# Splitting the channel mix of an RWKV stage into fp16 halves, with the gate's projection first

### What is the reference?

```python
# after the time mix:  x = x + (r * wkv) @ Wo.T        (called b_h1 in the kernel)
h  = ln(x)
hx = _shift(h)
xk = h * cmix_k + hx * (1 - cmix_k)
xr = h * cmix_r + hx * (1 - cmix_r)
kk = jnp.square(jax.nn.relu(xk @ Wck.T))               # [512 tokens, 2048]
out = x + jax.nn.sigmoid(xr @ Wcr.T) * (kk @ Wcv.T)    # back to [512 tokens, 512]
```

### What was edited?

Both operands of the hidden projection and of the last projection become pairs of fp16 values: an upper half (the value rounded to fp16) and a lower half (what is left of it). Each float32 product is replaced by three fp16 products into the same bank: upper x upper, upper x lower, lower x upper. The weights are scaled by 64 (`W_UP`) when they are split, in eight pieces of 128 x 2048; ScalarE makes the upper and VectorE the lower half. The gate's projection stays in float32, comes first, and is taken with one sigmoid; the addition of one and the reciprocal are gone. The hidden groups go through ringV: ScalarE writes the relu to one of four buffers, VectorE multiplies it by the bank (the square, scaled back), ScalarE makes the upper half and VectorE the lower. The last projection waits for each lower half by itself and no more for all 16 squares. The mix for the gate is made before the mix for the hidden projection. The diff is whole.

```diff
--- before.py
+++ after.py
@@ -214,7 +214,19 @@
         ar.take(3 * C * N)
         b_kk = arena[:, 3 * C * N:3 * C * N + 16 * N].rearrange("p (c n) -> p c n", c=16)
 
+        b_kk16 = hi_lo(flat(b_kk), 16)
+        b_wck16 = [hi_lo(v, C) for v in (flat(hT), arena[:, 11 * C * N:12 * C * N], arena[:, 12 * C * N:13 * C * N],
+                                         flat(b_wcr))]
+        b_mk16 = hi_lo(arena[:, 10 * C * N:11 * C * N], C)
+        b_wcv16 = [hi_lo(v, C) for v in (hn[:, 0:NT * D], *(wbuf[:, 1, 2048 * k:2048 * (k + 1)] for k in range(3)))]
+        b_sq = flat(b_mv).rearrange("p (k n) -> p k n", k=4)
         b_w, b_omk = stat(4), stat(20)
+
+        def b_weights(g):
+
+            if g < 4:
+                return slot(2, 0, 8192, c=C)[:, :, D * g:D * (g + 1)], b_wck16[g]
+            return slot(3, 2048 * (g - 4), 2048 * (g - 3), c=C), b_wcv16[g - 4]
 
         b_wkv = [arena[:, at:at + 8 * N].rearrange("p (k n) -> p k n", k=8)
                  for at in (9 * C * N, 11 * C * N, 0, 2 * C * N)]
@@ -383,7 +395,9 @@
         row_max, probs_made = sem("row_max"), sem("probs_made")
         stage_w_in = sem("stage_w_in")
         mix_half, mix_made, eps_made = sem("mix_half"), sem("mix_made"), sem("eps_made")
-        wkv_arg, wkv_exp, wkv_made, sq_made = sem("wkv_arg"), sem("wkv_exp"), sem("wkv_made"), sem("sq_made")
+        wkv_arg, wkv_exp, wkv_made = sem("wkv_arg"), sem("wkv_exp"), sem("wkv_made")
+        bw_hi, bw_split, mk_hi, mk_split = sem("bw_hi"), sem("bw_split"), sem("mk_hi"), sem("mk_split")
+        relued, sq_hi, sq_split = sem("relued"), sem("sq_hi"), sem("sq_split")
         gate_arg, gate_exp, oh_made = sem("gate_arg"), sem("gate_exp"), sem("oh_made")
         shifted = sem("shifted")
         moe_in_set, slots_made, rows_sent = sem("moe_in_set"), sem("slots_made"), sem("rows_sent")
@@ -657,21 +671,36 @@
                             ringV.fill(mm)
                 pe.drain().then_inc(slot_free, 1)
                 turn("B2", h_tok)
-                pe.wait_ge(slot_in[0], filled_at[2])
-                wck = slot(2, 0, 8192, c=C)
                 pe.wait_ge(mix_made, C * 4)
-                marks["kk"] = fillsS.n
-                square(ringS, wck, b_mk, outs=16)
+                pe.wait_ge(stage_w_in, 16)
+                for i in range(NT):
+                    to_rows(ringS, b_mv, b_wcr, i)
+                marks["rr"] = fillsS.n
+
+                def three(a, b):
+
+                    return [(a[0], b[0]), (a[0], b[1]), (a[1], b[0])]
+
+                marks["kk"] = fillsV.n
+                pe.wait_ge(mk_split, 1)
+                for f in range(16):
+                    pe.wait_ge(bw_split, f // 4 + 1)
+                    at = P * (f % 4)
+                    group(ringV, lambda k: ps[:, k, :],
+                          [m for c in range(C) for m in three([w[:, c, at:at + P] for w in b_wck16[f // 4]],
+                                                              [v[:, c, :] for v in b_mk16])])
                 pe.drain().then_inc(slot_free, 1)
-                pe.wait_ge(mix_made, C * 5)
-                pe.wait_ge(stage_w_in, 16)
-                pe.wait_ge(slot_in[1], filled_at[3])
-                wcv = slot(3, 0, 8192, c=16)
-                for i in range(NT):
-                    to_rows(ringS, b_mv, b_wcr, i)
-                pe.wait_ge(sq_made, 16)
-                for i in range(NT):
-                    to_rows(ringV, b_kk, wcv, i, ins=16)
+                for i in range(NT):
+                    bank = ringV.claim(pe)
+                    for f in range(16):
+                        if i == 0:
+                            pe.wait_ge(sq_split, f + 1)
+                            pe.wait_ge(bw_split, 4 + f // 4 + 1)
+                        for n, (a, w) in enumerate(three([v[:, f, P * i:P * (i + 1)] for v in b_kk16],
+                                                         [w[:, f % 4, :] for w in b_wcv16[f // 4]])):
+                            mm = nc.tensor.matmul(ps[:, bank, :], a, w, start=(f == 0 and n == 0),
+                                                  stop=(f == 15 and n == 2))
+                    ringV.fill(mm)
                 pe.drain().then_inc(slot_free, 1)
 
 
@@ -1171,12 +1200,46 @@
                         exps(n // 2 - 1)
                 exps(2)
                 exps(3)
+
+                def weights_upper(g):
+
+                    if g > 4:
+                        act.wait_ge(bw_split, g)
+                    src, (hi, _) = b_weights(g)
+                    nc.scalar.activation(hi, src, ACT.Copy, scale=W_UP).then_inc(bw_hi, 1)
+
+                def relu(f):
+
+                    act.wait_ge(ringV.filled, marks["kk"] + f + 1)
+                    if f >= 4:
+                        act.wait_ge(sq_split, f - 3)
+                    nc.scalar.activation(b_sq[:, f % 4, :], ps[:, ringV.banks[(marks["kk"] + f) % 4], :],
+                                         ACT.Relu).then_inc(relued, 1)
+
+                def square_upper(f):
+
+                    act.wait_ge(ringV.emptied, marks["kk"] + f + 1)
+                    nc.scalar.activation(b_kk16[0][:, f, :], b_sq[:, f % 4, :], ACT.Copy).then_inc(sq_hi, 1)
+
+                act.wait_ge(slot_in[0], filled_at[2])
+                weights_upper(0)
                 norm()
-                halves([("cmix_k", b_mk), ("cmix_r", b_mv)], "turn B2")
-                for f in range(16):
-                    from_bank(b_kk[:, f, :], whole, ACT.Relu)
-                for i in range(NT):
-                    from_bank(b_rr[:, i, :], whole, ACT.Exp, scale=-1.0)
+                halves([("cmix_r", b_mv), ("cmix_k", b_mk)], "turn B2")
+                act.wait_ge(mix_made, C * 5)
+                nc.scalar.activation(b_mk16[0], b_mk, ACT.Copy).then_inc(mk_hi, 1)
+                weights_upper(1)
+                for i in range(NT):
+                    from_bank(b_rr[:, i, :], whole, ACT.Sigmoid)
+                weights_upper(2)
+                weights_upper(3)
+                act.wait_ge(slot_in[1], filled_at[3])
+                for f in range(17):
+                    if f < 16:
+                        relu(f)
+                    if f:
+                        square_upper(f - 1)
+                    if f % 4 == 2:
+                        weights_upper(4 + f // 4)
 
             gates = [0]
 
@@ -1756,18 +1819,18 @@
                                      ALU.mult, ALU.add))
                 turned(b_xxT, "ln1")
 
-                def mixes(first, dsts):
+                def mixes(dsts):
 
                     own()
-                    for j, dst in enumerate(dsts):
+                    for j, dst in dsts:
                         for c in range(C):
                             halves_seen[0] += 1
                             dve.wait_ge(mix_half, halves_seen[0])
-                            k = 4 * (first + j) + c
+                            k = 4 * j + c
                             V.scalar_tensor_tensor(out=dst[:, c, S:], in0=b_xxT[:, c, 0:N - S], scalar=b_omk[:, k:k + 1],
                                                    in1=dst[:, c, S:], op0=ALU.mult, op1=ALU.add).then_inc(mix_made, 1)
 
-                mixes(0, (b_mk, b_mv, b_mr))
+                mixes(enumerate((b_mk, b_mv, b_mr)))
 
 
                 dve.wait_ge(wkv_exp, 1)
@@ -1825,22 +1888,50 @@
                 for step, c in ((exponents, 0), (exponents, 1), (sums, 0), (sums, 1),
                                 (exponents, 2), (exponents, 3), (sums, 2), (sums, 3)):
                     step(c)
+                def weights_lower(g):
+
+                    dve.wait_ge(bw_hi, g + 1)
+                    src, (hi, lo) = b_weights(g)
+                    V.scalar_tensor_tensor(out=lo, in0=src, scalar=W_UP, in1=hi, op0=ALU.mult,
+                                           op1=ALU.subtract).then_inc(bw_split, 1)
+
+                def squared(f):
+
+                    bank = ringV.take(dve)
+                    dve.wait_ge(relued, f + 1)
+                    ringV.empty(V.scalar_tensor_tensor(out=b_sq[:, f % 4, :], in0=ps[:, bank, :], scalar=1 / W_UP ** 2,
+                                                       in1=b_sq[:, f % 4, :], op0=ALU.mult, op1=ALU.mult))
+
+                def square_lower(f):
+
+                    dve.wait_ge(sq_hi, f + 1)
+                    V.tensor_tensor(b_kk16[1][:, f, :], b_sq[:, f % 4, :], b_kk16[0][:, f, :],
+                                    ALU.subtract).then_inc(sq_split, 1)
+
+                weights_lower(0)
                 for i in range(NT):
                     add_bank(b_h1, i)
                 norm(b_h1, h_tok, begun=True)
                 turned(b_xxT, "ln2")
-                mixes(3, (b_mk, b_mv))
-                for f in range(16):
-                    dve.wait_ge(ringS.emptied, marks["kk"] + f + 1)
-                    V.tensor_tensor(b_kk[:, f, :], b_kk[:, f, :], b_kk[:, f, :], ALU.mult).then_inc(sq_made, 1)
-                dve.wait_ge(ringS.emptied, marks["kk"] + 16 + NT)
```

(35 more changed lines are left out.)

### What did one profiled run look like?

How to read it: one execution, slowest core, us unless ns; L and a number is a source line. 1 busy time by engine, 2 the same in 40 slices (tenths; PEclk the granted TensorE clock), 3 DMA queues, 4 the chain that set the end, 5 groups by cost and what they waited for, 6 DMA issues and landing times.

```text
span 2392.3 us, 28637 instructions
## 1 busy us (share of the span) xinstructions
PE 2061.0 (86%) x11448; PEld 1189.2 (50%) x11448; DVE 1192.0 (50%) x2325; ACT 872.6 (36%) x1487; POOL 635.9 (27%) x268
## 2 busy tenths in 40 slices
PE   7989899898989996779889699499998957775996
PEld 3555455555555553334477477244444323234884
DVE  4545454645555466943454334412414769983111
ACT  3445444535344443311146356211122534431221
POOL 3253534526262520000000100000000059981001
PEclk9999999999999998889889899799999669896998
DMA  7020220202020104011269579556940000005885
GB/s 277 1 83 10 74 63 22 83 1 83 1 84 1 60 1 176 0 71 70 85 250 361 182 295 360 214 200 226 343 180 7 0 0 0 1 4 207 302 308 194
DMA packets 77444, 291.97 MB, mean 122 GB/s; under 512 B 6528, under 2 KB 37504, under 8 KB 64304
## 3 DMA queue, kind: packets, MB, share of 16 engines
q1 hardware_dynamic: 64496, 262.35, 29.8%
q10 hardware_dynamic: 10256, 19.40, 2.3%
q0 software_dynamic: 2560, 8.39, 1.0%
HBM read 275.18 MB, written 18.87 MB: 123 GB/s over the span
## 4 chain that ended last, share of the span: by engine, by line
PE 63%; DVE 9%; POOL 8%; issue 8%; ACT 7%; DMA 5%; SPq 1%; POOLq 0%; ACTq 0%; DVEq 0%
PE ps L445 38%; PE ps L715 11%; ACT arena L1070 3%; PE ps L852 2%; POOL arena L1451 2%; POOL arena L1462 2%; PE ps L535 2%; DMA wbuf<-in_ctxT 2%; PE ps L523 2%; PE ps L815 2%; POOL arena L1410 2%; DVE arena L1622 1%; PE ps L551 1%; DVE wbuf L1622 1%; POOL arena L1416 1%
## 5 line engine op out<-in xcount | busy, mean ns | idle before, releaser
L445 PE MATMUL ps<-arena,wbuf 128*128 128x400 f16 (+2 forms) x1920 | 451.8, 389 | 17.2 <-issue 15.0
L445 PE MATMUL ps<-wbuf,arena 128*128 128x512 f16 (+2 forms) x1528 | 403.7, 420 | 5.2 <-DVE arena L1622 4.5
L445 PEld LDWEIGHTS ps<-arena,wbuf 128*128 128x128 f16 (+1 forms) x1920 | 217.6, 117 | 230.9 <-issue 127.2
L715 PEld LDWEIGHTS ps<-arena,wbuf 128*128 128x128 f32 x2368 | 277.8, 197 | 16.4 <-issue 13.8
L715 PE MATMUL ps<-arena,wbuf 128*128 128x128 f32 x2368 | 278.9, 280 | 5.8 <-issue 5.8
L445 PEld LDWEIGHTS ps<-wbuf,arena 128*128 128x128 f16 (+2 forms) x1528 | 171.8, 116 | 213.6 <-issue 71.5
L1410 POOL TENSOR_TENSOR arena<-arena,cols 128x1601 f32<-128x1601 f32 x64 | 181.4, 2856 | 357.4 <-DVE small L1659 356.8
L1622 DVE SCALAR_TENSOR_TENSOR arena<-ps,arena 128x512 f16<-128x512 f32 (+2 forms) x236 | 140.3, 631 | 226.5 <-ACT arena L1023 226.5
L1000 ACT ACTIVATE arena<-ps 128x512 f32<-128x512 f32 x150 | 93.8, 635 | 383.3 <-PE ps L445 221.0
L1622 DVE SCALAR_TENSOR_TENSOR wbuf<-ps,wbuf 128x400 f16<-128x400 f32 (+3 forms) x256 | 138.3, 576 | 173.0 <-ACT wbuf L1023 172.2
L1023 ACT ACTIVATE wbuf<-ps 128x400 f16<-128x400 f32 (+3 forms) x256 | 121.7, 510 | 197.0 <-PE ps L445 193.3
(11 more groups left out here) (271 smaller groups left out, 2620.4 us busy)
## 6 DMA issues: line engine op xcount, KB each, us to landing
wbuf<-in_wC SPq DMA_DIRECT2D x20, 2052.0 KB, 7.7
wbuf<-in_wC SPq DMA_DIRECT2D x20, 2048.0 KB, 12.3
wbuf<-in_wF SPq DMA_DIRECT2D x15, 2048.0 KB, 8.1
wbuf<-in_ctx SPq DMA_DIRECT2D x48, 512.0 KB, 7.8
arena<-in_ctxT SPq DMA_DIRECT2D x24, 800.0 KB, 7.3
wbuf<-in_wF SPq DMA_DIRECT2D x15, 1024.0 KB, 8.0
wbuf<-in_wB SPq DMA_DIRECT2D x12, 1024.0 KB, 8.9
wbuf<-in_ctxT SPq DMA_DIRECT2D x14, 800.0 KB, 7.9
```

Source lines behind the costliest of these rows:

```text
L445: mm = nc.tensor.matmul(out(bank), a, b, start=(k == 0), stop=(k == len(pairs) - 1))
L715: mm = nc.tensor.matmul(ps[:, bank, P * f:P * (f + 1)], up[:, c, P * o:P * (o + 1)], c_xg[:, c, :], start=(c == 0), stop=(c == C - 1))
```

### What were the times without the change?

| | before |
|---|---|
| median of 3 runs | 2398.63 us (2393.15 to 2403.32) |
| profiled execution, its own time | 2394.07 us |
| its span in the trace | 2392.3 us |
| TensorE (PE) busy | 2061.0 us, 86% |
| VectorE (DVE) busy | 1192.0 us, 50% |
| ScalarE (ACT) busy | 872.6 us, 36% |
| GpSimd (POOL) busy | 635.9 us, 27% |
| mean granted TensorE clock | 0.919 |

### What did the forecast say?

TensorE was taken to bound the channel mix: 86.0 us of fp16 products plus 14.1 us for the gate make 100.1 against 126.8, so 2398.6 - 26.7 gives about 2372 us, between 2366 and 2383.

### Faster or slower?

Faster: a run takes 1.3% less time than it did.

| | before | changed |
|---|---|---|
| median, first comparison | 2397.86 us (4 executions) | 2364.62 us (4 executions, 2361.51 to 2366.72) |
| ratio, 95% interval | | 0.9867 (0.9851 to 0.9884) |
| span of the profiled execution | 2392.3 us | 2363.0 us |
| channel mix on TensorE, first gate or hidden product to last product | 126.8 us | 99.6 us |

The changed kernel is faster, and by more than was forecast: 33.2 us between the medians, 29.3 us between the two profiled spans, where 26.7 us were forecast for the channel mix. The stretch that the change touches is 27.1 us shorter.

What follows compares the result with a forecast made beforehand.

Steps and rivals of the forecast that it cites:

- The sum of products: Channel mix on TensorE: 384 fp16 products at 0.224 us plus 16 float32 gate products at 0.88, 100.1 us against 126.8.
- VectorE and ScalarE keep ahead: Hidden projection, per column of 128: VectorE needs 1.95 us, ScalarE 1.70, TensorE 2.7, so TensorE is not held up.
- a serial chain: Milder rival, hidden projection: relu, square, both halves and weight splits in series, 3.65 us a column, 2387 us; no own chance.
- a clock that falls in the hidden projection: Strongest rival: handoffs stall TensorE, its 192 products cost some 0.43 us each, 40 us more, 2411 us; slower: chance 0.03.
- the reciprocal and the exponential were hidden: Gate's sigmoid: the reciprocal that disappears was hidden behind TensorE; the prediction gave no size and did not name the exponential.
- The first weight split: Ahead of the hidden projection: the split's 2.29 us falls where VectorE waits 2.2 us for the output projection's first row.
- the base that the gain was taken from: Whole kernel: 2398.6 us as the time before the change, from which 26.7 us were taken.
- The allowance of 0 to 3 us for handoffs: Channel mix: 0 to 3 us allowed for handoffs between engines.

### Why was the prediction right in its mechanism and missed the time?

It was forecast that the kernel would get faster by 26.7 us, to 2372 us, between 2366 and 2383. The main cause of the measured gain is the one forecast: TensorE alone bounds the channel mix, and 128 float32 products of 0.862 us became 384 fp16 products of 0.217 us. Its stretch fell from 126.8 to 99.6 us, by 27.1, and with halves in one of the two projections alone the kernel gained 13.4 us, half of it. The time of 2364.62 us lay 1.4 us under the range all the same.

- **The sum of products: right within 0.5 us, by the luck of two errors that cancel.** The forecast took 0.88 us for a float32 product, an average over the whole stretch, and 14.1 us for the gate's 16. But the stretch starts with some 4.7 us at half clock (granted 0.50 for the first 4 us), which stay with whichever products come first; the gate's took 16.1 us. At full clock a float32 product costs 0.862 us: with the last projection left in float32 its 64 products took 55.19 us. The fp16 price of 0.224 us came from the next stage; here a row tile of 48 takes 10.36 us, 0.216 each (83.2 us for 384, with 41.6 for each projection, not 86.0). 16.1 + 83.2 + 0.3 of waiting is 99.6 against 100.1 forecast. The Trainium skill, "TensorE: Matmul & The Clock Gate", section "Wait — 56ns, not 53.3ns?", gives 215.7 ns for 512 columns at 2.4 GHz; the trace agrees with 0.216 us. "FP8 and Floating Point Precision", section "TensorE Precision Notes", in the Trainium skill says that a true float32 product is four passes; 0.862 / 0.2158 = 4.0 agrees, and three fp16 products for one of them leave three quarters.
- **That VectorE and ScalarE keep ahead: right, with less room than counted.** TensorE waited 0.3 us in 83 us. The forecast had 1.95 us for VectorE and 2.7 us for TensorE for each group of 128 hidden columns. With one of the three products left out the pair of engines became the bound at 2.09 us a group, since a relu queues behind a weight split on ScalarE; TensorE takes 2.59. The room is 0.5 us a group, not 0.75. The rivals of a serial chain at 3.65 us a group and of a clock that falls in the hidden projection did not come: the granted clock was 1.00 through both projections.
- **That the reciprocal and the exponential were hidden: right.** With only the order and the sigmoid changed, and so without them, TensorE's stretch was 127.9 against 126.8 us and the kernel was not faster (ratio 1.0008, 0.9995 to 1.0022; its median was 4.9 us the slower one). The first weight split, laid in VectorE's wait for the output projection, cost nothing either: the first row of that projection is taken 2.11 us after its first product before and 2.12 us after it now.
- **The step that failed: the base that the gain was taken from.** The forecast was 2398.63 - 26.7 = 2371.9 us, with the median of three executions of the kernel before, one of them of 2403 us, as if it were exact. It was high: the 22 executions of the kernel before in the two comparisons have a median of 2394.8 us and run from 2391.3 to 2405.7. From that base the same sum gives 2368.1 us, and the same 6 us to the quick side reach down to 2362, below the measured 2364.62. Of the 7.3 us between forecast and measurement the base makes 3.9 and the stretch (27.1 in place of 26.7) 0.4. Another 1.3 us is that the first four executions of the changed kernel happened to be on the quick side (2361.5 to 2366.7, the later six 2364.8 to 2372.9; all ten have 2365.9). The last 1.7 us stay open. The allowance of 0 to 3 us for handoffs, which widened the range on the slow side, measured 0.3.
- **What the spread goes with.** Of 18 executions of the kernel before, the two above 2400 us had a mean granted clock of 0.912 and 0.910; the other sixteen had 0.917 to 0.919 and took 2391.3 to 2396.8 us. The two slowest of the changed kernel (2369.8 and 2372.9 us) had 0.915 and 0.914, its quickest (2361.5 us) 0.919. Not all of the spread is of the clock: two executions of the very same changed program started the channel mix at 1039.4 and 1042.7 us.

What stays open: the difference of the medians of all executions is 28.8 us, and 27.1 us where six executions of the changed kernel and 18 of the kernel before shared a chip. The interval of that comparison (0.9863 to 0.9901, 24 to 33 us) holds both; a small gain outside the channel mix is neither shown nor excluded. It is also open why the kernel with the order and the sigmoid alone ran at a lower granted clock behind the channel mix (0.78 against 0.83 for 100 us).

### What carries over to other kernels?

Where TensorE bounds a stretch of float32 products at full clock, three fp16 products of halves take three quarters of its time, if the engines that split and empty need less than three quarters of TensorE's old time per group as well (2.09 us here, against 2.59); find that limit by counting what queues behind what on each of them, not only their sums. Price a product from records at the same granted clock, and leave a slow start with the products that come first. Before a gain of some 27 us is taken from a measured time, look at the spread of that time: a median of three with one execution of 2403 us lay 3.9 us above the median of 22, over half of what the forecast missed by. Here the mean granted clock of each execution told the two longest from the others.

### What did the runs show of the hardware?

After 6.8 to 6.9 us without a product TensorE was granted 0.50 of its clock for the first 4 us, 0.97 for the next 12 and 1.00 for the rest of the channel mix. A float32 product of 128x128 by 128x512 took 0.862 us at full clock and left two records; an fp16 one took 0.216 us. VectorE's operations on 512 columns, 0.68 to 0.69 us long in the records, start 0.60 us apart when none waits, so that a sum of their lengths overstates the engine's time by about an eighth. With the table of activation functions changed once for the sigmoid (1.28 us on ScalarE, behind the gate's products) no further load stood in the hidden projection: relu and copy followed on it without one. Of 18 executions of one program on one core the two with a mean granted clock of 0.912 and 0.910 took 2403 and 2406 us, the others, with 0.917 to 0.919, 2391 to 2397 us.
